# Normalising by rows of tokens: x turned by a product that also gives the logits, squared and scaled on ScalarE, and turned back

### Which function is being tuned?

```python
def _layernorm(x, axis=-1, eps=1e-05):
    m = jnp.mean(x, axis=axis, keepdims=True)
    v = jnp.var(x, axis=axis, keepdims=True)
    return (x - m) / jnp.sqrt(v + eps)
...
def _route(x, gate_w, gate_bias):          # 64 experts, 8 groups, the best 8 of the best 4 groups
    logits = x @ gate_w.T
    scores = jax.nn.sigmoid(logits)
    ...
    return rw                              # (T, 64) weights, 0 for the experts not taken
...
    x = hidden_states.reshape(B * S, H)
    rw = _route(x, gate_w, gate_bias)
    expert_out = jax.vmap(lambda gw_, uw_, dw_: _mlp(x, gw_, uw_, dw_))(Wg, Wu, Wd)
    routed = jnp.einsum('eth,te->th', expert_out, rw)
    shared = _mlp(x, Sg, Su, Sd)
...
x = L0_attn_up_x                           # (4, 1024, 128)
x = x + 0.5 * _L0_ffn_ref(_layernorm(x, axis=-1), ...)
x = x + _L0_attn_ref(_layernorm(x, axis=-1), ...)      # conv, state-space scan over 128 x 64 states, gate
x = x + 0.5 * _L0_ffn_ref(_layernorm(x, axis=-1), ...)
```

### What was edited?

A normalisation now has the tokens as weights: `turn` multiplies each 128-token piece of x, as the stationary operand, by the centring matrix, so that the centred tokens come out with tokens on the partitions. In feed-forward jobs the moving matrix is widened by 64 columns (centred gate weights), so that the same product gives the logits; a job's turn is two products in two banks. ScalarE copies the rows out, squares them piece by piece with a sum along the row, makes the reciprocal deviation as before, and scales the pieces by it; `back` turns them back with the identity, and ScalarE copies the result out. The variance products, the separate logit products, the spread products and VectorE's multiply are gone. The first job's fill has its own form (VectorE scales, fewer warming products), the second x block is loaded on its own ahead of the down weights, job 1's normalisation starts earlier, and the slot arithmetic follows. The core of the diff:

```diff
         IN_MACRO[macro_start(_m) + _s] = (_m, _s, _n)
 
-EXTRA = {"first job": 13, "first block": 52, "first decays": 60, "last job": LAST_SLOT + 9}
+EXTRA = {"first job": 10, "first block": 52, "first decays": 60, "last job": LAST_SLOT + 9}
...
@@ -119,15 +119,15 @@
 
...
         TAKEN.add(put(PREPARE, ROUTED[_j], _j, ROWS_OUT))
-    _at = max(SPLITS[_j - 1] + 3, ROUTED[_j - 1] - 10, 9, MIXED_AT[_blk] + 2 if _layer else 0)
-    _at = put(PREPARE, product_at(_at), _j, MEAN)
-    _at = put(PREPARE, product_at(_at + (2 if _j < NJOBS - 2 else 1)), _j, VAR)
-    _exp = put(PREPARE, exponentials_at(max(_at + 1, ROUTED[_j - 1] - 2)), _j, RSTD)
+    _at = max(SPLITS[_j - 1] + 3, ROUTED[_j - 1] - 10, MIXED_AT[_blk] + 2 if _layer else 0) if _j > 1 else ROUTED[0] - 1
+    _later = 1 if 1 < _j < NJOBS - 1 else 0
+    _at = put(PREPARE, product_at(_at), _j, TURN1)
+    put(PREPARE, _at + _later, _j, SQUARES, 0)
+    _at = put(PREPARE, product_at(_at + (2 if 1 < _j < NJOBS - 2 else 1)), _j, TURN2)
+    put(PREPARE, _at + _later, _j, SQUARES, 1)
+    if _j == 1:
+        put(PREPARE, ROUTED[0], 0, ROWS_OUT)
+    _exp = put(PREPARE, exponentials_at(max(_at + 1 + _later, ROUTED[_j - 1] - 2)), _j, RSTD)
     SCORED[_j] = put(PREPARE, _exp + (3 if _j > 2 else 4), _j, TANH)
-    _at = longer(put(PREPARE, product_at(_exp + 2), _j, SCALE), 70)
-    SPLITS[_j] = put(PREPARE, max(_at + 3, (_j - 1) * TILES + 1), _j, SPLIT)
+    put(PREPARE, _exp + 2, _j, SCALE)
+    _at = put(PREPARE, product_at(_exp + 3), _j, BACK)
+    SPLITS[_j] = put(PREPARE, max(_at + 2, (_j - 1) * TILES + 1), _j, SPLIT)
     longer((_j + 1) * TILES + LAG - 1, 68)
 for _slot, _part in enumerate(LAST_PARTS, SCORED[NJOBS - 1]):
     _at = put(PREPARE, _slot, NJOBS - 1, ROUTE, *_part, False)
 ROUTED[NJOBS - 1] = put(PREPARE, product_at(_at + 2), NJOBS - 1, ROWS_OUT)
 
...
-LN_MEAN, LN_VAR, LN_RSTD, LN_SPREAD, LEFT, RIGHT, TAP, CONV, CONV_X, DELTA, BC, EXPS = range(12)
+LN_TURN, LN_SQUARES, LN_RSTD, LN_SCALE, LN_BACK, LEFT, RIGHT, TAP, CONV, CONV_X, DELTA, BC, EXPS = range(13)
 MIXED_STEPS = []
 for _n in range(NBLK):
     if _n == 0:
-        _steps = {LN_MEAN: 49, LN_VAR: 50, LN_RSTD: EXTRA["first block"], LN_SPREAD: 54, LEFT: 55, RIGHT: 55, TAP: 55,
+        _steps = {LN_TURN: 49, LN_SQUARES: 50, LN_RSTD: EXTRA["first block"], LN_SCALE: 53, LN_BACK: 54, LEFT: 55, RIGHT: 55, TAP: 55,
                   CONV: 56, CONV_X: 57, DELTA: 58, EXPS: EXTRA["first decays"], BC: 62}
     else:
         _summed = (JOBS.index((0, _n)) + 1) * TILES + LAG - 1
-        _steps = {LN_MEAN: product_at(max(macro_start(SETS * (_n - 1) + 1), _summed + 3))}
-        _steps[LN_VAR] = product_at(_steps[LN_MEAN] + 2)
-        _steps[LN_RSTD] = exponentials_at(_steps[LN_VAR] + 1)
...
+        _steps[LN_SQUARES] = _steps[LN_TURN] + 1
+        _steps[LN_RSTD] = exponentials_at(_steps[LN_SQUARES] + 1)
+        _steps[LN_SCALE] = next(s for s in range(_steps[LN_RSTD] + 2, SLOTS)
+                                if SCALE not in [step for _, step, *_ in PREPARE.get(s, ())])
+        _steps[LN_BACK] = product_at(_steps[LN_SCALE] + 1)
+        _steps[LEFT] = product_at(_steps[LN_BACK] + 2)
         _steps[RIGHT] = product_at(_steps[LEFT] + 1)
         _steps[TAP] = _steps[RIGHT]
...
             load_quad(1)
+            load(s_x[1], (x_block(1), x_in[:, BLK:2 * BLK]))
             half = TILES * P // 2
             load(s_wd[0], (wd[:, 0:half], wd_in[:, 0:half]))
             for c in range(2, QUADS):
                 load_quad(c)
             load(s_wd[1], (wd[:, half:], wd_in[:, half:]))
-            load(s_x[1], (x[:, BLK:], x_in[:, BLK:]))
+            load(s_x[2], (x[:, 2 * BLK:], x_in[:, 2 * BLK:]))
...
-            def centred(dst, src):
-                return mm(dst, centre[:, :], src)
-
-            def variance(dst, squares):
+            def turn(dst, blk, tiles, cols):
+
+                for k, t in enumerate(tiles):
+                    i = mm(dst[:, k * cols:(k + 1) * cols], x[:, blk * BLK + t * P:blk * BLK + (t + 1) * P], centre[:, 0:cols])
+                return i
+
+            def back(dst, src):
                 for t in range(SUB):
-                    i = mm(dst[:, t:t + 1], squares[:, t * P:(t + 1) * P], mean_w[:, :])
+                    i = mm(dst[:, t * P:(t + 1) * P], src[:, t * P:(t + 1) * P], eye[:, :])
                 return i
 
-            def spread_rstd(dst, rstd):
+            def first_logits(dst):
                 for t in range(SUB):
-                    i = mm(dst[:, t * P:(t + 1) * P], rstd[:, t:t + 1].broadcast_to([P, P]), eye[:, :])
-                return i
-
-            def logit_products(dst):
-                for t in range(SUB):
-                    i = mm(dst[:, BLK // 2 + t * EXPERTS:BLK // 2 + (t + 1) * EXPERTS], cent[:, t * P:(t + 1) * P],
-                           gate_w_sb[:, :])
+                    i = mm(dst[:, t * EXPERTS:(t + 1) * EXPERTS], x[:, t * P:(t + 1) * P], centre[:, P:])
                 return i
 
             def keep_warm(count):
@@ -527,20 +534,15 @@
                     mm(SPREAD, xh[:, 3 * BLK:3 * BLK + P], xh[:, 3 * BLK:4 * BLK])
 
             def prepare(j, step, *part):
-                if step == MEAN:
+                if step == TURN1:
                     pe.wait_ge(*x_ready(j))
-                    centred(free_bank(("mean", j)), x_block(JOBS[j][1])).then_inc(s_mean, 1)
-                if step == VAR:
-                    dst = free_bank(("var", j))
-                    pe.wait_ge(s_sq, j + 1)
-                    i = variance(dst, sq)
-                    if j:
-                        i = logit_products(dst)
-                    i.then_inc(s_var, 1)
-                if step == SCALE:
-                    dst = free_bank(("spread", j))
-                    pe.wait_ge(s_rstd, j + 1)
-                    spread_rstd(dst, f_rstd).then_inc(s_rstd_ps, 1)
+                    turn(free_bank(("turn0", j)), JOBS[j][1], (0, 1), P + EXPERTS).then_inc(s_turn_ps, 1)
+                if step == TURN2:
+                    turn(free_bank(("turn1", j)), JOBS[j][1], (2, 3), P + EXPERTS).then_inc(s_turn_ps, 1)
+                if step == BACK:
+                    dst = free_bank(("back", j))
+                    pe.wait_ge(s_scaled, SUB * (j + 1))
+                    back(dst, turned).then_inc(s_back, 1)
...
             def mixer_step(n, step):
-                if step == LN_MEAN:
+                if step == LN_TURN:
                     pe.wait_ge(s_xadd, job_of[0, n] + 1)
-                    centred(free_bank(("m_mean", n)), x_block(n)).then_inc(m_mean, 1)
-                if step == LN_VAR:
-                    dst = free_bank(("m_var", n))
-                    pe.wait_ge(m_squared, n + 1)
-                    variance(dst, m_sq).then_inc(m_var, 1)
-                if step == LN_SPREAD:
-                    dst = free_bank(("m_spread", n))
-                    pe.wait_ge(m_rstd, n + 1)
-                    spread_rstd(dst, x_rstd).then_inc(m_rstd_ps, 1)
+                    turn(free_bank(("m_turn", n)), n, range(SUB), P).then_inc(m_turn_ps, 1)
+                if step == LN_BACK:
+                    dst = free_bank(("m_back", n))
+                    pe.wait_ge(m_scaled, SUB * (n + 1))
+                    back(dst, m_sq).then_inc(m_back, 1)
                 if step == LEFT:
                     dst = free_bank(("left", n))
...
             pe.wait_ge(s_centre, 16)
-            prepare(0, MEAN)
-            keep_warm(2)
-            pe.wait_ge(s_const, 2)
-            prepare(0, VAR)
+            pe.wait_ge(*x_ready(0))
+            turn(free_bank(("turn", 0)), 0, range(SUB), P).then_inc(s_turn_ps, 2)
+            keep_warm(3)
             pe.wait_ge(s_gate_w, 16 * 3)
+            mm(free_bank(("gate", 0))[:, 0:EXPERTS], centre[:, 0:P], gate_w_sb[:, :]).then_inc(s_gate_ps, 1)
+            keep_warm(4)
             dst = free_bank(("logits", 0))
-            pe.wait_ge(s_cent, 1)
-            logit_products(dst).then_inc(s_logits, 1)
+            pe.wait_ge(s_gate_c, 1)
+            first_logits(dst).then_inc(s_logits, 1)
             keep_warm(6)
-            prepare(0, SCALE)
-            keep_warm(7)
+            dst = free_bank(("back", 0))
+            pe.wait_ge(s_scaled, SUB)
+            back(dst, turned).then_inc(s_back, 1)
+            keep_warm(6)
             for t in range(SLOTS + LAG):
                 if t < SLOTS:
                     gate_up(t)
-                    if t == ROUTED[0]:
-                        keep_warm(10)
                     for what in PREPARE.get(t, ()):
+                        if what[0:2] == (0, ROWS_OUT):
+                            keep_warm(4)
                         prepare(*what)
                     for n, step in MIXER.get(t, ()):
-                        if n == 0 and step == LN_MEAN:
+                        if n == 0 and step == LN_TURN:
                             pe.wait_ge(s_small, 16 * 8)
                         mixer_step(n, step)
...
```

(182 more changed lines are left out.)

### What did one profiled run look like?

The page is one execution under the profiler, slowest core; times in us unless marked ns, Lnnn a source line. Parts: engine busy times, 40 slices in busy tenths (PEclk is TensorE's granted clock), DMA queues, the critical chain, the costliest instruction groups (busy, mean ns, idle before and its releaser), DMA issues. The chain is left out here.

```text
span 1988.7 us, 25159 instructions
## 1 busy us (share of the span) xinstructions
PE 1918.3 (96%) x7920; PEld 818.3 (41%) x7920; DVE 1662.0 (84%) x2557; ACT 1240.5 (62%) x1865; POOL 1627.4 (82%) x1622
## 2 busy tenths in 40 slices
PE   9999999999999999999999999999999999999999
PEld 4443443444334443443434434444344334334444
DVE  5737889899998999998999899998998988988533
ACT  5436767667666676675666666677666666565322
POOL 3646999988898899977989899789888897889455
PEclk9999999999999999999999999999999999999999
DMA  6002002100020002000200020002100020010000
GB/s 247 1 1 74 22 22 59 42 19 26 24 73 22 17 27 80 22 22 22 74 27 22 22 74 22 27 27 62 35 20 24 27 75 27 16 29 15 1 6 6
DMA packets 30278, 72.59 MB, mean 37 GB/s; under 512 B 4672, under 2 KB 5440, under 8 KB 27712
## 3 DMA queue, kind: packets, MB, share of 16 engines
q1 hardware_dynamic: 30144, 70.98, 11.1%
HBM read 62.58 MB, written 8.39 MB: 36 GB/s over the span
## 5 line engine op out<-in xcount | busy, mean ns | idle before, releaser
L1099 POOL TENSOR_TENSOR hid<-hid,rw 128x512 f32<-128x512 f32 x704 | 890.8, 1278 | 177.2 <-DVE hid L955 116.1
L795 ACT ACTIVATE silu_g<-bank 128x512 f32<-128x512 f32 x736 | 426.4, 596 | 612.3 <-PE bank L498 604.8
L498 PE MATMUL bank<-hid,wd 128*128 128x512 f32 x1472 | 759.0, 600 | 3.2 <-POOL hid L1099 2.8
L1110 POOL TENSOR_TENSOR arena<-arena 128x512 f32<-128x512 f32 x512 | 651.6, 1273 | 106.4 <-DVE arena L984 46.5
L955 DVE SCALAR_TENSOR_TENSOR hid<-bank,silu_g 128x512 f32<-128x512 f32 x736 | 488.9, 681 | 247.4 <-PE bank L498 140.8
L498 PE MATMUL bank<-xh,wu_high 128*128 128x512 f16 x1440 | 431.3, 381 | 37.3 <-DVE hid L955 34.5
L498 PE MATMUL bank<-xh,wg_high 128*128 128x512 f16 x1472 | 441.0, 381 | 18.1 <-ACT silu_g L795 15.7
L974 DVE TENSOR_TENSOR bank<-bank,arena 128x512 f32<-128x512 f32 x512 | 355.3, 694 | 32.4 <-PE bank L498 25.6
L984 DVE TENSOR_TENSOR_SCAN arena<-arena,carry,bank 128x512 f32<-128x512 f32 x256 | 327.7, 1280 | 9.0
L498 PEld LDWEIGHTS bank<-hid,wd 128*128 128x128 f32 x1472 | 272.6, 191 | 149.7 <-issue 50.2
L787 ACT ACTIVATE arena<-arena,a_neg 128x512 f32<-128x512 f32 x512 | 327.3, 710 | 1.5 <-DVE arena L984 0.2
(11 more groups left out here) (110 smaller groups left out, 837.1 us busy)
## 6 DMA issues: line engine op xcount, KB each, us to landing
arena<-bc_rows SPq DMA_DIRECT2D x128, 256.0 KB, 3.6
arena<-delta_rows SPq DMA_DIRECT2D x8, 1024.0 KB, 5.7
arena<-dx_rows SPq DMA_DIRECT2D x8, 1024.0 KB, 7.5
arena<-weights_in SPq DMA_DIRECT2D x11, 512.0 KB, 10.9
wd<-wd_in SPq DMA_DIRECT2D x2, 1472.0 KB, 12.8
delta_rows<-m_sq SPq DMA_DIRECT2D x32, 64.0 KB, 1.7
dx_rows<-m_cent SPq DMA_DIRECT2D x32, 64.0 KB, 1.7
bc_rows<-bc_sb SPq DMA_DIRECT2D x8, 256.0 KB, 2.0
```

Source lines behind the costliest of these rows:

```text
L498: return pe.matmul(dst, lhsT, rhs, start=start, stop=stop)
L795: act.activation(silu_g[to, t % S_RING * BLK:(t % S_RING + 1) * BLK], bank[of, at(("g", t)), :], ACT.Silu, scale=1.0 / WS).then_inc(s_silu, 1)
L1099: pool.tensor_tensor(h, h, rw[:, j % 2 * BLK:(j % 2 + 1) * BLK], ALU.mult).then_inc(s_hid, 1)
L1110: pool.tensor_tensor(s, s, c_row[u % C_RING], ALU.mult).then_inc(s_term, 1)
```

### How long did it take before?

| | |
|---|---|
| median of three runs | 1989.13 us (1988.07 to 1989.71) |
| profiled execution | 1990.47 us, span 1988.7 us, mean granted clock 0.995 |
| TensorE (PE) busy | 1918.3 us, 96% |
| VectorE (DVE) busy | 1662.0 us, 84% |
| GpSimd (POOL) busy | 1627.4 us, 82% |
| ScalarE (ACT) busy | 1240.5 us, 62% |

### What did the forecast say?

The prediction took TensorE as the bound: 31 us of removed products plus 1 us for the first job's fill made 32 us, of which about four fifths, 26 us, would be kept. Predicted 1963 us, range 1954 to 1978.

### Faster or slower?

Change in run time: -0.89%.

The changed kernel took 1970.91 us in the median against 1988.6 us of the kernel before beside it: a ratio of 0.9911, 95% interval 0.9896 to 0.9926, or 15 to 21 us less. The profiled execution spans 1969.0 us against 1988.7 us. TensorE is busy 1888.8 us instead of 1918.3, 29.5 us less, and idle 80.2 us instead of 70.4. The span's 19.7 us are the difference of the two.

The account below looks back on a forecast made before the run.

Parts of the forecast that it names:

- TensorE as the bound: Between 400 and 1800 us TensorE is busiest, 1349.60 of 1400 us, so its time per normalisation is what counts.
- The sum of products: Normalisation products on TensorE: 4.15 to 2.61 us per job, 3.07 to 2.12 us per mixer block, 31 us removed.
- the mean's: Eight one-column TensorE instructions in each normalisation before the change, taking 0.95 us.
- The allowance of 1 us for the first job's fill: First job's shorter fill: 1 us more saved, an estimate that no profile row bears.
- VectorE's lost multiplies: VectorE loses a 0.68 us multiply per normalisation, 16 us, so it does not become the bound.
- four fifths of 32 us: Share of TensorE's saving expected to be kept, 26 us, as ScalarE's added work delays some silu.
- ScalarE's amount of work: Twelve instructions or so of near 0.3 us replace two of 0.6 us, about 3 us more per job.
- The prediction's fear: ScalarE's pieces ahead of silu make TensorE wait 2 us per normalisation, 46 against 32 us saved: 2003 us; slower 0.07.

### Why was the prediction right, and where its loss was mis-sized?

**The main cause.** TensorE paces this kernel. The change took 29.5 us from its busy time (1918.3 to 1888.8 us) by dropping the one-column variance products, the separate logit products and the separate products that spread the deviation, in favour of a turn and a turn back; 9.6 us came back as waits for ScalarE's silu, which frees the banks of the gate and up products (15.7 to 25.3 us), and the kernel became 17.7 us faster (1988.6 to 1970.91 us, 15 to 21 us by the interval; 19.7 us between the spans of the profiled executions). Shown by runs: with products of about the removed cost, whose results nothing reads, put back into the changed kernel it took 1996.76 us, 24 to 26 us more; the kernel before without the variance products alone took 1973.16 us, 16 us less.

**TensorE as the bound.** The prediction read it from 1349.60 busy us of 1400 in the middle of the span, and that held. What is put back costs nearly its whole time: the products added to the changed kernel (21.8 + 9.6 us by their rows) raised TensorE's busy time by 28.7 us, and the time by 24 to 26 us (the profiled span by 27.7). What is taken out comes back less fully: without the variance products the kernel before lost 19.9 us of busy time and became 16 us faster, with 3 us more of waits for VectorE's hidden rows.

**The sum of products.** Forecast were 2.61 us per feed-forward job instead of 4.15, and 31 us in all. Measured were 1.63 us for the turn (forecast 1.55) and 1.07 us for the turn back (1.06), 2.70 us per job; with 2.15 us per mixer block (8 x 9.9/72 + 1.05) the rows give 15 x 1.45 + 8 x 0.92 = 29 us, and the busy time fell by 29.5. (The one-column products that the prediction calls the mean's are those of the variance.) The allowance of 1 us for the first job's fill, for which the prediction had no row, was too large: the first gate product starts at 13.18 instead of 13.56 us, 0.4 us earlier.

**VectorE's lost multiplies.** It is 16.7 us less busy (1662.0 to 1645.3), as forecast, and that bought nothing that can be seen: with TensorE's time put back, the changed kernel, multiplies gone, was 0.2 to 0.4% slower than the kernel before. That is the sum of everything but TensorE's products; putting the multiplies back alone was not tried.

**The step that was mis-sized.** The prediction kept four fifths of 32 us, 26 us, taking that silu would be delayed a little; the measured saving is 17.7 us, inside the range of 11 to 35 us that 1954 to 1978 means, but a third short. The fifth that was given up, 6 us, was a judgement without a sum behind it; in the trace TensorE's idle time grew by 9.8 us. ScalarE's amount of work was close (58 us in 23 normalisations, 2.5 us each, forecast 3), though in more and shorter pieces: 312 instructions more, 13 to 14 per normalisation instead of ten. What was missed is where it stands. The scans run in macros, groups of four or five slots. At the start of each macro ScalarE runs 5.1 us without a silu (two table loads of 1.28 us, four decays in 2.54 us), and TensorE's ring of four banks carries it about that long: with the squares left out, the place of a 1.27 us wait has none. Where the step behind the turn fell into the last slot of a macro, four squares with their row sums stood directly ahead of the load and made TensorE wait 1.27 us two slots later, two squares 0.69 us; that is nine new waits, 7.9 us. A tenth grew from 0.97 to 3.51 us, only in part by the squares: it was 2.63 us with them moved and 2.10 us without them, and what the rest comes from was not tested. With the squares one slot earlier, in the slot of their turn, and every other step where it was, the kernel took 1961.34 us (0.9854, 0.9829 to 0.9879), and the waits for silu were 17.2 us; with the squares left out, 1960.27 us and 16.0 us. So the place of the squares, not the amount of ScalarE's work, took about 10 us of the gain (9.6 us by the medians, 11 by the ratios). Moving the logarithm and exponential away from those places instead gave nothing (1973.45 us): the waits of 1.27 us fell only to 0.94 us, and others arose.

**The way it could have ended slower.** The prediction's fear was 2 us of waiting in each of 23 normalisations, 46 us. The mechanism was real and came to 9.6 us: waits arose or grew at ten of the 23 normalisations, and all but one of them were under 1.3 us.

The Trainium skill, page "ScalarE: Activation LUTs", section "What ACT_TABLE_LOAD costs", puts a table load at about 1283 ns and an ACTIVATE with immediate scale and bias at 186 ns + 0.833 ns per element, with 93 ns more for a pointer operand. As an estimate from the page's figures, a 128-column square would take 293 ns and a scaling by a column of factors 386 ns. The trace agrees: it has 1283 ns for the load, 301 ns for the square and 391 ns for the scaling.

### What carries over to other kernels?

Taking time from the engine that paces returned most of it here (two thirds of the 29.5 us in the profiled executions with the squares where they stood), so a move from TensorE to an engine with a third of its time free can pay even where it adds twice as many microseconds there. But busy share does not tell whether that engine has room in the slot where the new work goes: look for its longest stretch without the work that the pacing engine waits for (here two table loads around the decays), and keep the new pieces out of the slot directly ahead. One slot's shift of nothing but the squares was worth about 10 us, over half of what the whole change had brought.

### What did the runs show of the hardware?

- A square with a row sum is two instructions on ScalarE, the ACTIVATE of 0.30 us for 128x128 and an ACTIVATION_READ_ACCUMULATOR of 0.19 us; four pairs take 1.26 us from 400.12 us on, where one 128x512 square took 0.59 us.
- Behind the longest wait TensorE ran slower for a while. Around and after its 3.51 us the granted clock was 0.89 and 0.94 in the two stretches of 10 us from 1250 us on (a mix of full and half clock), and a down product there took 1.80 us instead of 1.02 us. The clock also fell at this place behind 2.63 us of waiting (0.99 and 0.84, squares moved) and 2.10 us (0.86 and 0.97, squares left out), and stayed at 1.00 behind 0.97 us in the kernel before. No run changes that wait alone, so that it is the cause is likely but not shown:

```profile
1250.00:1260.00 10.00, 6.49 (x29) 2.60 (x28) 8.87 (x16) 9.13 (x23) 7.69 (x11) 0.89 0.17 52
```

```profile
1257.44 0.72 PE L508 MATMUL bank<-xh,wg_high 128*128 128x512 f16 x2 [3.51 <-ACT silu_g L817]
1257.95 0.63 PE L508 MATMUL bank<-xh,wg_low 128*128 128x512 f16 x1
...
1259.66 1.80 PE L508 MATMUL bank<-hid,wd 128*128 128x512 f32 x2
```

The first line is the kernel after by stretches (window, length, busy us of PE, PEld, DVE, ACT and POOL, granted clock, DMA share, GB/s), the others its TensorE timeline.
